# Moving the reciprocal of the softmax sums behind three steps of the router's top-2 chain on VectorE

## The chip, the cores and the metric

The kernel runs on one core of a Trainium2 chip. The metric is the device time of one execution in microseconds (us). The kernel before took 929.47 us as the median of 3 runs (928.41 to 929.69).

## The reference

One block of a network works on a picture of 160 x 160 positions with 64 channels. First comes attention within each of the 160 rows, then a mixture of experts for each position, both with a residual. Cut to what matters:

```
xn   = layernorm(x)                       # over the 64 channels
bias = einsum('bijd,dh->bhij', xn, Wb)    # one table for all rows
q, k, v = xn @ Wq, xn @ Wk, xn @ Wv       # 4 heads of 32
sim  = q k^T * 32**-0.5 + bias, masked
o    = softmax(sim) @ v
x    = x + (o * sigmoid(xn @ Wg)) @ Wo

t    = tokens of x;  tn = layernorm(t)
probs = softmax(tn @ router_w + router_b)         # 8 experts
top_p, top_i = top_k(probs, 2);  top_p /= sum(top_p)
t    = t + sum over the 2 of top_p * (tn @ expert_w[top_i] + expert_b[top_i])
```

## The kernel before, in words

The rows are taken in 40 groups of 4 rows, that is 640 tokens, which are held as 5 slabs of 128. A first phase (some 100 us) normalises x, turns it and builds the bias table. The rest is 40-odd steps, and a step works on several groups at once: `step(n)` does the scores and the softmax of group n, the attention output of group n-1, the second normalisation and the router of group n-2 and the experts of groups n-2 to n-4. Every engine has its own `step`, a list of calls in a fixed order, and runs it in that order; semaphores tie the engines together. Nothing plans the order at run time: an instruction that waits holds up all that stands behind it on its engine.

VectorE's part of a step that bears on the change, with the lines of the profile:

- `row_max(n+1, 1)` (L818) and `logits(n-2)` (L881): the maxima of the next group's scores, and the router's logits, 128 x 40.
- `route(n-2, k)` for k = 1 to 12 (L890 to L902): the choice of the two best experts. Each k is one small instruction on SBUF tiles of 128 x 40 or 128 x 5, and each waits on the semaphore `rt_step` for the k before it. k = 6 is L895 (scalar_tensor_tensor), k = 7 L897 (a reduction), k = 8 L898 and k = 9 L899 (tensor_tensor with both inputs in SBUF), k = 10 L900 (a reduction), k = 11 L901, k = 12 L902.
- `invert(n, ps_m)` (L834): the reciprocal of the softmax sums, 128 x 160, read from the PSUM bank `ps_m`, written to `rinv`. It waits for TensorE's `row_sums` (L1133, L1135).
- `qk_low(n+2, a, 1, 1, ps_o)` (L772): the low half of a key projection, read from the bank `ps_o`.
- then the shares of the experts (L913 to L920), `attention_out` (L856), and so on to the next step's `gated` (L841) and `normed` (L849).

Who takes what from these:

- ScalarE: `rinv_high` (L576) copies `rinv` to 16 bits once `invert` is done; right behind it in ScalarE's list stand `router_exp` (L614), which waits for k = 12, and `exponent(n+1, 0)` (L545).
- GpSimd (POOL): its list has `og_low` twice (L416), `residual` (L442, tile `base`), `rinv_low` (L410, which waits for `rinv_high`) and then `mix_halves` (L428) of the next round. All of these are tensor_tensor instructions on SBUF tiles.
- TensorE: after `scores(n, 0)` it has `project_out` (L1225 to L1227) into `ps_m`, which may not start before `invert` has read that bank (`take(bank, ...)` waits for `rinv_done`), then `project_qk` into `ps_x` (L1066, L1067), then `project_v_rest` into `ps_o` (L1182), which waits until `qk_low` has read that bank. `spread_inverse` (L1144, L1145) uses `rinv` only in the second half of the next step.

Of the kernel before, what the change touches and what calls it, by code (L numbers as in the profile page):

```python
# [37 lines left out]
def need(eng, sem, value):  # L38

    if isinstance(value, int) and value <= 0:  # L40
        return
    eng.wait_ge(sem, value)


def build(nc, x, Wq, Wk, Wv, Wg, Wo, Wb, router_w, router_b, expert_w, expert_b, mask, out):
    with ExitStack() as ctx:
# [10 lines left out]
        ps_m = ctx.enter_context(nc.psum_tensor("ps_m", [P, 512], F32))  # L57
# [162 lines left out]
        def on(g):  # L220

            return not isinstance(g, int) or 0 <= g < GROUPS

        def later(g):

            return on(g) and not (isinstance(g, int) and g == 0)
# [431 lines left out]
        def _(dve):  # L658
# [107 lines left out]
            def qk_low(g, a, k, c, bank):  # L766

                dve.wait_ge(qkh_done[k][c], g + 1)
                for half_ in range(2):
                    need(dve, sa_done[half_], g - 1)  # L770
                cols = slice(CH * c, CH * c + CH)
                dve.scalar_tensor_tensor(out=qk_lo[a][k][:, cols], in0=bank[:, 0:CH], scalar=1.0 / UP,  # L772
                                         in1=qk_hi[a][k][:, cols], op0=ALU.mult, op1=ALU.subtract).then_inc(qkl_done[k][c], 1)
# [39 lines left out]
            def row_max(g, c):  # L813

                slots = 3 - c
                dve.wait_ge(mx_done[c], g + 1)
                need(dve, mt_done[c], g)
                dve.tensor_reduce(negm[c][:, :, 0:slots], psS[:, :, 0:slots * N].rearrange("i h (s j) -> i h s j", s=slots),  # L818
                                  AX.X, ALU.max, negate=True).then_inc(max_done[c], 1)

            def rest_max(g):

                dve.wait_ge(max_done[0], g + 1)
                for c in range(2):
                    need(dve, mt_done[c], g)
                dve.tensor_tensor(am[:, :, :, 0:2],
                                  quad[:].rearrange("p (c k) -> p c k", c=2).unsqueeze(2).broadcast_to([P, 2, H, 2]),
                                  negm[0][:, :, 2:3].unsqueeze(1).broadcast_to([P, 2, H, 2]), ALU.mult).then_inc(am_done, 1)

            def invert(g, bank):  # L830

                dve.wait_ge(sum_done, g + 1)
                need(dve, rl_done, g)
                dve.reciprocal(rinv[:], bank[:, 0:N]).then_inc(rinv_done, 1)  # L834

            def gated(g, a, c, bank):

                dve.wait_ge(at_done[c], g + 1)
                dve.wait_ge(g_evac[c], g + 1)
                need(dve, og_done[c], g)  # L840
                dve.scalar_tensor_tensor(out=ogu[c][:], in0=gate[a][:, CH * c:CH * c + CH], scalar=1.0,  # L841
                                         in1=bank[:, 0:CH], op0=ALU.add, op1=ALU.mult).then_inc(ogu_done[c], 1)

            def normed(g, c, bank):

                dve.wait_ge(ogu_done[c], g + 1)
                dve.wait_ge(rb_done[c], g + 1)
                need(dve, ogl_done[c], g)
                dve.tensor_tensor(og[:, CH * c:CH * c + CH], ogu[c][:], bank[:, 0:CH], ALU.mult).then_inc(og_done[c], 1)  # L849
# [28 lines left out]
            def logits(g, bank):  # L878

                dve.wait_ge(rt_done, g + 1)  # L880
                dve.tensor_tensor(lg[:], bank[:, 0:T * E].rearrange("p (t e) -> p t e", t=T), rb[:], ALU.add).then_inc(lg_done, 1)  # L881

            def route(g, k):

                L, tt, red = lg[:], dve.tensor_tensor, dve.tensor_reduce
                if k == 1:
                    dve.wait_ge(lg_done, g + 1)
                else:
                    dve.wait_ge(rt_step, 12 * g + k - 1)
                if k == 1: i = red(rs[:, 0, :], L, AX.X, ALU.max)  # L890
                if k == 2: i = tt(rt[:, 0], L, wide(rs[:, 0, :]), ALU.is_equal)
                if k == 3: i = tt(rt[:, 1], rt[:, 0], order[:], ALU.mult)
                if k == 4: i = red(rs[:, 1, :], rt[:, 1], AX.X, ALU.max)
                if k == 5: i = tt(rt[:, 2], rt[:, 1], wide(rs[:, 1, :]), ALU.is_equal)
                if k == 6: i = dve.scalar_tensor_tensor(out=rt[:, 3], in0=rt[:, 2], scalar=-FAR, in1=L,  # L895
                                                        op0=ALU.mult, op1=ALU.add)
                if k == 7: i = red(rs[:, 2, :], rt[:, 3], AX.X, ALU.max)  # L897
                if k == 8: i = tt(rt[:, 4], rt[:, 3], wide(rs[:, 2, :]), ALU.is_equal)  # L898
                if k == 9: i = tt(rt[:, 5], rt[:, 4], order[:], ALU.mult)  # L899
                if k == 10: i = red(rs[:, 3, :], rt[:, 5], AX.X, ALU.max)  # L900
                if k == 11: i = tt(rt[:, 6], rt[:, 5], wide(rs[:, 3, :]), ALU.is_equal)  # L901
                if k == 12: i = tt(rs[:, 4, :], rs[:, 2, :], rs[:, 0, :], ALU.subtract)  # L902
                i.then_inc(rt_step, 1)
# [24 lines left out]
            def weigh(g, t, bank):  # L928

                dve.wait_ge(e_done[t], g + 1)  # L930
                dve.wait_ge(rt_tail, 7 * g + 5)

                i = WEIGHED.index(t)
                if i >= 2: dve.wait_ge(mix_step[WEIGHED[i - 2]], 3 * g + 1)
                else: need(dve, mix_step[WEIGHED[i::2][-1]], 3 * (g - 1) + 1)
                dve.scalar_tensor_tensor(out=prod_of(t)[:], in0=bank[:].rearrange("p (e c) -> p e c", e=E), scalar=1.0 / UP,  # L936
                                         in1=coef[:, t, :].unsqueeze(2).broadcast_to([P, E, D]),
                                         op0=ALU.mult, op1=ALU.mult).then_inc(prod_done[t], 1)

            def finish(g, a, bank):  # L940

                dve.wait_ge(cb_done, g + 1)
                dve.wait_ge(base_done, g + 1)
                need(dve, res_stored[a], 8 * g - 8 * a)
                dve.scalar_tensor_tensor(out=res[a][:], in0=bank[:, 0:T * D].rearrange("p (t d) -> p t d", t=T), scalar=1.0 / UP,
                                         in1=base[:], op0=ALU.mult, op1=ALU.add).then_inc(res_done, 1)

            def step(n, a):
                b = 1 - a
                if on(n - 1): gated(n - 1, b, 0, ps_o)  # L950
                if on(n - 4): finish(n - 4, a, ps_m)
                if on(n + 1): rest_max(n + 1)
                if on(n - 1): gated(n - 1, b, 1, ps_x)
                if on(n - 1): normed(n - 1, 0, ps_x)
                if on(n - 1): normed(n - 1, 1, ps_o)
                if on(n - 3): weigh(n - 3, 3, ps_m)
                for k in range(6, 8):
                    if on(n - 3): share(n - 3, k)
                if on(n - 3): weigh(n - 3, 4, ps_o)
                if later(n + 2): qk_low(n + 2, a, 1, 0, ps_m)  # L960
                if later(n + 2): qk_low(n + 2, a, 0, 0, ps_x)
                if on(n + 1): row_max(n + 1, 1)
                if on(n - 2): logits(n - 2, ps_x)
                for k in range(1, 4):
                    if on(n - 2): route(n - 2, k)
                for k in range(4, 7):
                    if on(n - 2): route(n - 2, k)
                if on(n): invert(n, ps_m)
                for k in range(7, 10):
                    if on(n - 2): route(n - 2, k)  # L970
                for k in range(10, 13):
                    if on(n - 2): route(n - 2, k)
                if later(n + 2): qk_low(n + 2, a, 1, 1, ps_o)
                for k in range(1, 3):
                    if on(n - 2): share(n - 2, k)
                if on(n - 1): attention_out(n - 1, b, ps_m)
                for k in range(3, 6):
                    if on(n - 2): share(n - 2, k)
                if on(n - 1): total2(n - 1, b)
                if on(n - 2): weigh(n - 2, 0, ps_m)  # L980
                if on(n - 1): mean2(n - 1, b)
                if later(n + 2): qk_low(n + 2, a, 0, 1, ps_x)
                if on(n + 2): row_max(n + 2, 0)
                if on(n - 1): sumsq2(n - 1, b)
                if on(n - 2): weigh(n - 2, 1, ps_r)

            run_steps(dve, step)


# [337 lines left out]
```

## Time and profile before

| | before |
|---|---|
| median of 3 runs | 929.47 us |
| profiled execution, its own time | 929.69 us |
| its span (first to last instruction) | 927.5 us |
| TensorE busy | 827.3 us, 89% |
| VectorE busy | 764.0 us, 82% |
| GpSimd busy | 641.3 us, 69% |
| ScalarE busy | 485.1 us, 52% |
| mean granted TensorE clock | 0.976 of full |
| one step in the middle of the run | 19.3 us |

"Busy" counts the time in which an engine has an instruction in work; an instruction that has been issued and cannot go on counts too. The time of an execution is some 2 us more than its span. Line numbers are those of the kernel's file.

### The profile page before, as it was taken

How to read it: one execution, taken by the hardware profiler on the slowest of the kernel's cores; microseconds unless marked ns; L12 is line 12 of the kernel's file. 1: busy time of each engine (PE TensorE's matmuls, PEld its weight loads, DVE VectorE, ACT ScalarE, POOL GpSimd, SP SyncE). 2: the span in 40 equal slices, each digit the busy share in tenths (PEclk: the TensorE clock that was granted, in tenths of full speed). 3: DMA queues.
4: the chain of work that ended last, by engine and by line, in shares of the span. 5: the costliest groups of instructions: out<-in, count | busy, mean ns of one | idle time of the engine just before them, and what ended most of it. 6: DMA issues, size and time to landing. Idle time of an engine off the chain costs nothing.

```text
span 927.5 us, 40888 instructions
## 1 busy us (share of the span) xinstructions
PE 827.3 (89%) x15528; PEld 535.3 (58%) x15528; DVE 764.0 (82%) x1813; ACT 485.1 (52%) x1049; POOL 641.3 (69%) x1029
## 2 busy tenths in 40 slices
PE   2999688999999999999999999999999999999743
PEld 1898245656666565655666556565565656655421
DVE  8998435888888888888888888888888888888764
ACT  3886236554555545555455554555545555465410
POOL 6993002667777677776777767777677777777786
PEclk9999989999999999999999999999999999999975
DMA  4563000010110111001110010100100001100000
GB/s 128 184 200 133 12 16 24 24 52 32 39 32 28 42 35 35 28 28 43 35 35 28 28 45 33 35 28 28 49 32 32 28 28 49 35 23 24 16 15 15
DMA packets 32460, 40.82 MB, mean 44 GB/s; under 512 B 6288, under 2 KB 27280, under 8 KB 32400
## 3 DMA queue, kind: packets, MB, share of 16 engines
q1 hardware_dynamic: 31920, 39.95, 13.1%
q8 instruction: 43, 0.70, 0.3%
q14 instruction: 17, 0.14, 0.1%
q10 hardware_dynamic: 480, 0.02, 0.0%
HBM read 13.74 MB, written 6.55 MB: 22 GB/s over the span
## 4 chain that ended last, share of the span: by engine, by line
PE 44%; DVE 26%; issue 17%; POOL 9%; ACT 3%; DMA 0%; DVEq 0%; POOLq 0%; ACTq 0%
PE psS L1102 7%; DVE negm L818 6%; PE psS L1077 4%; POOL ln_s L375 3%; PE ps_o L1159 3%; DVE k_lo L772 2%; PE ps_x L1162 2%; PE ps_x L1159 2%; PE ps_o L1162 2%; PE psS L1109 2%; PE psS L1121 2%; PE ps_m L1234 2%; DVE q_lo L772 2%; POOL xn L378 2%; DVE rt L899 2%
## 5 line engine op out<-in xcount | busy, mean ns | idle before, releaser
L428 POOL TENSOR_TENSOR add<-prod 128x256 f32<-128x256 f32 x160 | 115.9, 725 | 142.3 <-DVE prod L936 142.3
L818 DVE TENSOR_REDUCE negm<-psS 128x12 f16<-128x1920 f32 x80 | 146.0, 1825 | 13.2 <-PE psS L1087 8.0
L375 POOL TENSOR_TENSOR ln_s<-ln_s,half 128x5 f32<-128x5 f32 (+1 forms) x60 | 86.1, 1435 | 39.1 <-DVE ln_s L874 31.0
L433 POOL TENSOR_TENSOR add<-add 128x128 f32<-128x128 f32 x200 | 91.1, 455 | 0.1
L601 ACT ACTIVATE hl<-xn 128x320 f16<-128x320 f32 x40 | 18.8, 470 | 129.5 <-POOL xn L378 129.5
L545 ACT ACTIVATE pt_b<-psS 128x1920 f32<-128x1920 f32 x40 | 70.8, 1770 | 29.8 <-PE psS L1121 29.8
L1077 PE MATMUL psS<-bm,ident 128*128 128x480 f16 (+1 forms) x320 | 68.4, 336 | 8.5 <-ACT pt_a L545 3.1
L435 POOL TENSOR_TENSOR ymix<-add 128x64 f32<-128x64 f32 x200 | 64.7, 323 | 15.7
L416 POOL TENSOR_TENSOR og_lo<-og,og_hi 128x320 f16<-128x320 f32 x80 | 62.5, 799 | 17.6 <-ACT og_hi L582 17.6
L849 DVE TENSOR_TENSOR og<-ogu,ps_x 128x320 f32<-128x320 f32 x40 | 19.5, 488 | 62.3 <-issue 59.5
L1102 PE MATMUL psS<-bt_hi,ident 128*128 128x320 f16 (+1 forms) x320 | 68.5, 337 | 2.3 <-DVE negm L818 2.3
L1102 PE MATMUL psS<-bt_lo,ident 128*128 128x320 f16 (+1 forms) x320 | 68.6, 338 | 0.0
L410 POOL TENSOR_TENSOR rinv_lo<-rinv,rinv_hi 128x160 f16<-128x160 f32 x40 | 19.7, 491 | 59.3 <-ACT rinv_hi L576 59.2
L552 ACT ACTIVATE v_main<-ps_x 128x512 f32<-128x512 f32 x40 | 23.9, 597 | 66.6 <-PE ps_x L1173 66.6
L378 POOL TENSOR_TENSOR xn<-xc,ln_s 128x320 f32<-128x320 f32 (+1 forms) x60 | 54.2, 904 | 5.3 <-POOL ln_s L375 1.1
L936 DVE SCALAR_TENSOR_TENSOR prod<-ps_m,coef 128x512 f32<-128x512 f32 x80 | 54.7, 684 | 2.7 <-PE ps_m L1235 2.5
L595 ACT ACTIVATE sq<-xc 128x320 f32<-128x320 f32 x40 | 18.9, 472 | 72.3 <-POOL xc L394 72.3
L545 ACT ACTIVATE pt_a<-psS 128x1280 f32<-128x1280 f32 x40 | 49.5, 1237 | 3.8 <-PE psS L1111 3.8
L1077 PEld LDWEIGHTS psS<-bm,ident 128*128 128x128 f16 x320 | 27.2, 98 | 38.5 <-ACT pt_a L545 23.8
L834 DVE RECIPROCAL rinv<-ps_m 128x160 f32<-128x160 f32 x40 | 45.8, 1145 | 1.7 <-PE ps_m L1135 1.7
L1102 PEld LDWEIGHTS psS<-bt_lo,ident 128*128 128x128 f16 x320 | 31.7, 99 | 23.7 <-issue 1.0
L772 DVE SCALAR_TENSOR_TENSOR q_lo<-ps_x,q_hi 128x320 f16<-128x320 f32 x80 | 38.5, 482 | 6.8 <-ACT q_hi L530 6.6
(274 smaller groups left out, 2960.9 us busy)
## 6 DMA issues: line engine op xcount, KB each, us to landing
xin<-in_x SPq DMA_DIRECT2D x20, 320.0 KB, 3.0
xs_all<-xs_pair SPq DMA_DIRECT2D x20, 320.0 KB, 2.5
xs_q<-xs_all SPq DMA_DIRECT2D x40, 160.0 KB, 2.1
xs_v<-xs_all SPq DMA_DIRECT2D x40, 160.0 KB, 2.1
xin<-in_x SPq DMA_DIRECT2D x40, 160.0 KB, 2.2
out<-res SPq DMA_DIRECT2D x40, 160.0 KB, 1.9
w_raw<-in_expert_w SPq DMA_DIRECT2D x2, 128.0 KB
eb_raw<-in_expert_b SPq DMA_DIRECT2D x15, 2.0 KB
```

The lines of the kernel that those rows point to most:

```text
L375: pool.tensor_tensor(ln_s[a][:, 3, 0:w], ln_s[a][:, 2, 0:w], half[:, 0:w], ALU.pow).then_inc(own, 1)
L378: pool.tensor_tensor(xn[a][:, 0:w], xc[a][:, 0:w], ln_s[a][:, 3, 0:w].unsqueeze(2).broadcast_to([P, w, D]), ALU.mult).then_inc(own, 1)
L416: pool.tensor_tensor(og_lo[:, cols], og[:, cols], og_hi[:, cols], ALU.subtract).then_inc(ogl_done[c], 1)
L428: pool.tensor_tensor(add1[t % 2][:], prod_of(t)[:, 0:4, :], prod_of(t)[:, 4:8, :], ALU.add).then_inc(mix_step[t], 1)
L433: pool.tensor_tensor(add2[t % 2][:], add1[t % 2][:, 0:2, :], add1[t % 2][:, 2:4, :], ALU.add).then_inc(mix_step[t], 1)
L435: pool.tensor_tensor(ymix[:, t, :], add2[t % 2][:, 0, :], add2[t % 2][:, 1, :], ALU.add).then_inc(mix_step[t], 1)
L545: act.activation(pt[:].rearrange("p h s i -> p h (s i)"), psS[:, :, 0:slots * N], ACT.Exp).then_inc(exp_done[c], 1)
L772: dve.scalar_tensor_tensor(out=qk_lo[a][k][:, cols], in0=bank[:, 0:CH], scalar=1.0 / UP, in1=qk_hi[a][k][:, cols], op0=ALU.mult, op1=ALU.s ...
L818: dve.tensor_reduce(negm[c][:, :, 0:slots], psS[:, :, 0:slots * N].rearrange("i h (s j) -> i h s j", s=slots), AX.X, ALU.max, negate=True) ...
L936: dve.scalar_tensor_tensor(out=prod_of(t)[:], in0=bank[:].rearrange("p (e c) -> p e c", e=E), scalar=1.0 / UP, in1=coef[:, t, :].unsqueeze ...
L1077: mm(psS[:, h, 0:(3 - c) * N], lhsT=ident16[:], rhs=bm3[:, h].rearrange("i s j -> i (s j)")[:, 0:(3 - c) * N], start=True, stop=False)
L1102: mm(psS[:, h, 0:slots * N], lhsT=ident16[:], rhs=part[:, h].rearrange("j s i -> j (s i)")[:, 0:slots * N], start=part is bt3_hi, stop=False)
```

## The change

The call of `invert` in VectorE's step is moved down by one loop: it stood between `route` k = 6 and k = 7, and stands between k = 9 and k = 10. No other engine's list changes, no wait is added or removed, and the instructions and their operands are the same.

```diff
                 for k in range(4, 7):
                     if on(n - 2): route(n - 2, k)
-                if on(n): invert(n, ps_m)
                 for k in range(7, 10):
                     if on(n - 2): route(n - 2, k)
+                if on(n): invert(n, ps_m)
                 for k in range(10, 13):
                     if on(n - 2): route(n - 2, k)
```

## Rows read from the trace of the kernel before

**Rows 1.** The page's chain that ended last: shares of the span by engine.
```profile
PE 44%; DVE 26%; issue 17%; POOL 9%; ACT 3%; DMA 0%; DVEq 0%; POOLq 0%; ACTq 0%
```

**Rows 2.** The chain of waits, 500 to 545 us: start, length, engine, tile, line.
```profile
513.84 0.29 PE ps_o L1182 x8
...
522.74 0.23 DVE og L849
...
532.70 0.50 DVE k_lo L772
533.25 0.30 PE ps_o L1182 x8
```

**Rows 3.** Timeline of VectorE, an ordinary step: start, length, line, operation, shapes.
```profile
509.00 0.37 DVE L892 TENSOR_TENSOR rt<-rt,order 128x40 f32<-128x40 f32 x1
...
509.87 0.68 DVE L895 SCALAR_TENSOR_TENSOR rt<-rt,lg 128x40 f32<-128x40 f32 x1
510.47 1.15 DVE L834 RECIPROCAL rinv<-ps_m 128x160 f32<-128x160 f32 x1
511.53 0.13 DVE L897 TENSOR_REDUCE rs<-rt 128x5 f32<-128x40 f32 x1
511.70 0.41 DVE L898 TENSOR_TENSOR rt<-rt,rs 128x40 f32<-128x40 f32 x1
512.15 0.46 DVE L899 TENSOR_TENSOR rt<-rt,order 128x40 f32<-128x40 f32 x1
512.64 0.20 DVE L900 TENSOR_REDUCE rs<-rt 128x5 f32<-128x40 f32 x1
...
513.10 0.17 DVE L902 TENSOR_TENSOR rs<-rs 128x5 f32<-128x5 f32 x1
513.21 0.49 DVE L772 SCALAR_TENSOR_TENSOR k_lo<-ps_o,k_hi 128x320 f16<-128x320 f32 x1
```

**Rows 4.** Timeline of GpSimd in the same step.
```profile
508.86 0.46 POOL L433 TENSOR_TENSOR add<-add 128x128 f32<-128x128 f32 x1
...
509.67 1.57 POOL L416 TENSOR_TENSOR og_lo<-og,og_hi 128x320 f16<-128x320 f32 x2
511.20 0.86 POOL L442 TENSOR_TENSOR base<-ymix,x 128x320 f32<-128x320 f32 x1
512.06 0.49 POOL L410 TENSOR_TENSOR rinv_lo<-rinv,rinv_hi 128x160 f16<-128x160 f32 x1
```

**Rows 5.** The reduction L893 in all steps: min/median/max in ns.
```profile
L893 DVE TENSOR_REDUCE rs<-rt x40: 194/195/197, 163.2 to 909.5; 128x5 f32<-128x40 f32 x40
```

**Rows 6.** Timeline of VectorE in an odd step.
```profile
529.78 0.71 DVE L895 SCALAR_TENSOR_TENSOR rt<-rt,lg 128x40 f32<-128x40 f32 x1
...
531.65 0.20 DVE L898 TENSOR_TENSOR rt<-rt,rs 128x40 f32<-128x40 f32 x1
```

**Rows 7.** Timeline of GpSimd in the odd step.
```profile
528.90 1.54 POOL L416 TENSOR_TENSOR og_lo<-og,og_hi 128x320 f16<-128x320 f32 x2
530.40 0.85 POOL L442 TENSOR_TENSOR base<-ymix,x 128x320 f32<-128x320 f32 x1
```

**Rows 8.** Timeline of TensorE in the odd step; PEld is a weight load, brackets its idle time.
```profile
531.62 0.12 PEld L1225 LDWEIGHTS ps_m<-w_hi,og_hi 128*128 128x128 f16 x1 [0.24 <-DVE rinv L834]
...
532.24 0.30 PE L1066 MATMUL ps_x<-xs_q,w_hi 128*128 128x320 f16 x1
532.38 0.30 PE L1067 MATMUL ps_x<-xs_q,w_lo 128*128 128x320 f16 x1
```

**Rows 9.** Timeline of ScalarE in the ordinary step.
```profile
513.30 0.21 ACT L614 ACTIVATE rs<-rs 128x5 f32<-128x5 f32 x1 [1.32 <-DVE rs L902]
```

**Rows 10.** L899 in the first and the last of the 32 ordinary steps, VectorE's timeline.
```profile
184.27 0.47 DVE L899 TENSOR_TENSOR rt<-rt,order 128x40 f32<-128x40 f32 x1
...
820.68 0.45 DVE L899 TENSOR_TENSOR rt<-rt,order 128x40 f32<-128x40 f32 x1
```

**Rows 11.** Who waited for whom: total us, times, longest.
```profile
DVE og L849 <- issue: 59.5, 39, 2.4
```

## The prediction

> **What bounds the kernel now.** I read the page's chain first, then the chain of waits through two steps, then the timelines of VectorE and GpSimd side by side in the stretch that the change touches. The page gives the chain mostly to TensorE (44%) and VectorE (26%) [rows 1]. The chain of waits shows how a step of 19.3 us is shared out [rows 2]. TensorE holds it from `project_v_rest` (L1182 at 513.84) to the second product for `normed` (L849 at 522.74), about 8.9 us; VectorE holds it from there to the end of `qk_low` on `ps_o` (L772, 532.70 + 0.50 = 533.20); then TensorE starts the next L1182 at 533.25, 0.05 us later. So whatever VectorE's list gains or loses between L849 and L772 goes into the step one for one. VectorE's 59.5 us of waiting before L849 [rows 11], 1.5 us a step, is slack of VectorE against TensorE in the other half; it does not shield TensorE's start at L1182. The change lies in VectorE's half.
>
> Within it, the small instructions do not all take their own time. A reduction of this chain takes 194 to 197 ns in each of 40 steps [rows 5], and a tensor_tensor of 128 x 40 that nothing disturbs takes 0.20 us (L898 in the odd step [rows 6]). In the ordinary step L898 takes 0.41 us and L899 0.46 us [rows 3]. GpSimd explains both: L898 starts at 511.70 and ends at 512.11, and GpSimd's `base` runs from 511.20 to 512.06; L899 starts at 512.15 and ends at 512.61, and GpSimd's `rinv_lo` runs from 512.06 to 512.55 [rows 3, 4]. The same holds for L892 (ends 509.37, GpSimd's L433 ends 509.32) and for L895: the two `og_lo` run from 509.67 to 511.24, so the first ends near 510.44, and L895, issued at 509.87, ends at 510.55 [rows 3, 4]. In the odd step L895 ends at 530.49, and the second `og_lo` at 530.44 [rows 6, 7]. So a VectorE instruction with two SBUF inputs that meets a GpSimd instruction stands until that one ends, and is over 0.05 to 0.1 us later; one such instruction slips in between two of GpSimd's, and the next one then meets the second. The reciprocal reads PSUM and takes 1.15 us with `og_lo` and `base` beside it [rows 3, 4]; I take it as immune.
>
> **The rule behind it.** The Trainium skill, page "SBUF — State Buffer", section "Who interferes with whom", says the same of pairs: a VectorE instruction with two SBUF inputs contends with a GpSimd instruction that reads SBUF, a reduction never does, and the order of issue decides who stands. The last clause could send part of the bill to GpSimd instead, and its `base` would start behind L898. The trace speaks against more than a trifle: `base` takes 0.86 us here and 0.85 us in the odd step [rows 4, 7], where different VectorE work stands beside it. By the rule the result would be the forecast below with up to 0.1 us a step more.
>
> **The change, step by step**, with times counted from 510.47, the start of the reciprocal before. GpSimd's second `og_lo` then ends at 0.77 (509.67 + 1.57), `base` runs from 0.73 to 1.59 and `rinv_lo` from 1.59 to 2.08 [rows 4]. Before, the reciprocal's 1.1 us covered the second `og_lo` and a third of `base` with an instruction that does not care; k = 8 lost 0.21 us to `base`, k = 9 0.26 us to `rinv_lo`, 0.47 us in all. After:
> - k = 6 ends at 0.08 as now; k = 7 starts 0.04 later, 0.12, as reductions do behind their predecessor (L899's end 512.61, L900's start 512.64), and ends at 0.32.
> - k = 8 starts at 0.35 and stands until `og_lo` ends at 0.77: ends at 0.83. That is 0.28 us lost.
> - k = 9 starts at 0.87. `base` has begun at 0.73, so it stands until 1.59 and ends at 1.65: 0.58 us lost.
> - the reciprocal needs nothing from k = 9 and starts as it does behind k = 6 now, 0.08 us before that one's recorded end (510.47 against 510.55): 1.57. Its sums have been there long, since it has no wait of its own in these steps now. It ends at 2.72.
> - k = 10 starts 1.06 us behind the reciprocal's start, as k = 7 does now (510.47 to 511.53): 2.63. Right behind the reciprocal a reduction's slot is 0.17 us (511.53 to 511.70), then k = 11 takes 0.23 us (half of 512.64 to 513.10) and k = 12 to L772 takes 0.11 us (513.10 to 513.21). L772 starts at 3.14 to 3.16; before it was 2.74 [rows 3].
> - `rinv_lo` is now 1.57 us later, since it waits for the reciprocal, and no longer meets k = 9. That is inside the sum. Its new place, about 3.15 to 3.65, lies beside L772, which reads PSUM, and just before GpSimd's long wait for the next `mix_halves`.
>
> So VectorE reaches and ends L772 0.41 us later. The short way to the same number: from the end of `base` to L772 there were 1.15 us (1.59 to 2.74); now the reciprocal's 1.06 us stand in them in place of k = 9 with its stall (0.49 us, 512.15 to 512.64) and of 0.16 us of gaps.
>
> The other users of `rinv`: TensorE's `project_out` may start 0.06 us behind the reciprocal (it ends at 530.42 + 1.14 = 531.56 in the odd step, and the weight load goes at 531.62 [rows 8]). From there to the end of `project_qk` are 0.90 us (531.62 to 532.38 + 0.14, the pitch of L1066 to L1067). New: 2.72 + 0.06 + 0.90 = 3.68. L1182 needs this and the end of L772, 3.15 + 0.49 = 3.64, plus the 0.06 to 0.14 us that it takes to react (513.62 + 0.08 = 513.70 against 513.84; 533.20 against 533.25). Both paths come out at 3.70 to 3.78, against 3.37 now (513.84): 0.33 to 0.41 us by row, and the L772 path moves by 0.41. The cover of `project_out`, some 0.9 us of idle TensorE, is then used up. ScalarE's `rinv_high` (0.34 us) is over at about 3.1 and k = 12 at 3.2, so `router_exp` goes 0.41 us later than the 513.30 of now [rows 9] and so does the exponent behind it. All that stands between L1182 and L849 moves with L1182, and GpSimd's list, which is fed from VectorE in that half, moves too; its place against k = 6 stays.
>
> **The sum.** 32 of the 40 steps have the ordinary pattern (L899 at 0.45 to 0.47 us, from 184.27 to 820.68 [rows 10]): 32 x 0.41 = 13.1 us. In two odd steps (about 415 and 530 us) GpSimd's work is 0.7 us earlier against VectorE: k = 8 would stand until `base` ends 0.83 us behind the reciprocal's old start (531.25 [rows 7]), k = 9 is free, and L772 comes 0.35 us later: 0.7 us. The first steps have no router or no GpSimd beside it: 0. Of the last three I take 0, within 1 us either way, since there GpSimd's own list is on the chain. Together 13.8 us. On the profiled execution's 929.69 us (its span is 927.5) that is 943.5; the median of the runs shown is 0.2 us lower: 943.3 us.
>
> Ends of the uncertain term: a stall per step between that of the ordinary two instructions before (0.47 us, which would leave the change at nothing) and what I have (0.86 us), and, upward, 0.1 us if `base` starts only behind L898 and 0.1 us for TensorE's reaction. I take 0.41 net because L899 before shows exactly the case of k = 9 after: issued 0.09 us behind the start of a GpSimd instruction, it waited to its end.
>
> **Rivals.**
> - *The chain slips past GpSimd (faster).* If k = 8 and k = 9 did not stand in their new place, the change would move them out of the way of `base` and `rinv_lo` and win the 0.47 us that they lose now: L772 at 2.28, as in the odd step, where it stands at 532.70 - 530.42. Price: 32 x 0.46 = 14.7 us, 915 us. If k = 8 stands and k = 9 passes, L772 comes at 2.57, 32 x 0.17 = 5 us, 924 us. It decides if k = 9 is issued before 0.73, the start of `base`; k = 8 would have to be free of `og_lo` for it. For: L898 is at 0.20 us in the odd step. Against: there GpSimd was idle.
> - *The late reciprocal costs TensorE more (slower still).* `project_out` loses its cover, both paths to L1182 lie within 0.1 us of each other, and each 0.1 us more on it is 3.3 us. With 0.1 to 0.3 us more: 947 to 953 us. For: TensorE waits for `rinv` already in the odd step [rows 8]. Against: it costs 0.06 us there.
> - *Slack takes it (no change).* The 0.41 us would have to be idle time of TensorE between L1182 and L849; the chain of waits shows that stretch full. 929 us. Within 0.2% (1.9 us, about what a measurement of this kernel can tell from nothing) six sevenths of the 13.8 us would have to be gone.
>
> **Chances.** Forecast (slower by 9 to 17 us) 0.68; slower by more than that 0.13; slower by 2 to 9 us, part of it hidden, 0.06; no change 0.05; faster 0.08. That is faster 0.08, within 0.2% 0.05, slower 0.87. The range: 938 us (0.26 us a step, two thirds of the effect) to 949 us (0.6 us a step), which takes in the pushed `base` and a slower TensorE start.
>
> **What would show it.** VectorE's timeline after: L898 near 0.5 us and L899 near 0.8 us in the ordinary step, L895 unchanged, the reciprocal about 1.6 us behind the end of L895's slot, `rinv_lo` behind L902 and meeting nothing, L772 to L1182 unchanged at 0.1 us, steps of 19.7 us. I am wrong if L899 takes 0.20 us there, if the place of `og_lo` and `base` against L895 has moved, or if the steps stay at 19.3 us with these stalls in them.

## The result, and the profile after

The changed kernel takes 945.18 us (median of 4 runs, 943.13 to 945.79) against 928.95 us for the kernel before in the same comparison (4 runs, 928.41 to 929.69). The ratio is 1.0167 with a 95% interval of 1.0153 to 1.018: slower by 1.7%, 16 us. The forecast was 943.3 us in a range of 938 to 949. The profiled execution of the changed kernel took 944.0 us, 14.3 us more than that of before (929.69); its span is 941.9 us. Its granted TensorE clock is 0.976 of full, as before.

The timeline of VectorE in an ordinary step of the changed kernel (start, length, line, operation; the answer to [rows 3]):

```profile
515.26 0.20 DVE L894 TENSOR_TENSOR rt<-rt,rs 128x40 f32<-128x40 f32 x1
515.49 0.68 DVE L895 SCALAR_TENSOR_TENSOR rt<-rt,lg 128x40 f32<-128x40 f32 x1
516.20 0.20 DVE L897 TENSOR_REDUCE rs<-rt 128x5 f32<-128x40 f32 x1
516.43 0.49 DVE L898 TENSOR_TENSOR rt<-rt,rs 128x40 f32<-128x40 f32 x1
516.95 0.78 DVE L899 TENSOR_TENSOR rt<-rt,order 128x40 f32<-128x40 f32 x1
517.66 1.15 DVE L834 RECIPROCAL rinv<-ps_m 128x160 f32<-128x160 f32 x1
518.72 0.13 DVE L900 TENSOR_REDUCE rs<-rt 128x5 f32<-128x40 f32 x1
518.89 0.20 DVE L901 TENSOR_TENSOR rt<-rt,rs 128x40 f32<-128x40 f32 x1
519.12 0.17 DVE L902 TENSOR_TENSOR rs<-rs 128x5 f32<-128x5 f32 x1
519.23 0.49 DVE L772 SCALAR_TENSOR_TENSOR k_lo<-ps_o,k_hi 128x320 f16<-128x320 f32 x1
```

GpSimd in the same stretch of the changed kernel (the answer to [rows 4]):

```profile
515.29 1.57 POOL L416 TENSOR_TENSOR og_lo<-og,og_hi 128x320 f16<-128x320 f32 x2
516.83 0.85 POOL L442 TENSOR_TENSOR base<-ymix,x 128x320 f32<-128x320 f32 x1
519.25 0.49 POOL L410 TENSOR_TENSOR rinv_lo<-rinv,rinv_hi 128x160 f16<-128x160 f32 x1 [1.57 <-ACT rinv_hi L576]
```

Read the two together. The second `og_lo` ends at 516.86, and L898 ends at 516.92; `base` ends at 517.68, and L899 at 517.73. L898 and L899 took 0.41 and 0.46 us before and take 0.49 and 0.78 us now. From the start of L895 to the start of L772 there are 3.74 us (515.49 to 519.23); before there were 3.34 (509.87 to 513.21). `rinv_lo` now starts with L772, which reads PSUM, and holds up nothing.

### The profile page after: what moved, and what is told of

It is laid out like the page before. It is cut to its first block, busy times and chain, and to the rows that moved or that the text cites. A ratio compares the mean times of both kernels' runs of the same rounds, so it can differ in the third digit from the quotient of the medians.

```text
span 941.9 us, 40888 instructions
## 1 busy us (share of the span) xinstructions
PE 823.1 (87%) x15528; PEld 536.0 (57%) x15528; DVE 780.6 (83%) x1813; ACT 485.2 (52%) x1049; POOL 641.3 (68%) x1029
## 4 chain that ended last, share of the span: by engine, by line
PE 45%; DVE 29%; issue 15%; POOL 7%; ACT 2%; DVEq 0%; DMA 0%; POOLq 0%; ACTq 0%
PE psS L1102 7%; DVE negm L818 6%; DVE rinv L834 5%; PE psS L1077 5%; PE ps_o L1159 3%; POOL ln_s L375 3%; DVE rt L895 3%; PE ps_x L1159 2%; PE ps_o L1162 2%; PE ps_x L1162 2%; DVE rt L898 2%; DVE q_lo L772 2%; POOL xn L378 2%; PE psS L1109 2%; DVE rt L892 2%
## 5 line engine op out<-in xcount | busy, mean ns | idle before, releaser
L601 ACT ACTIVATE hl<-xn 128x320 f16<-128x320 f32 x40 | 18.8, 470 | 129.5 <-POOL xn L378 129.5
L1077 PE MATMUL psS<-bm,ident 128*128 128x480 f16 (+1 forms) x320 | 68.4, 336 | 7.4 <-ACT pt_a L545 3.3
L1225 PE MATMUL ps_m<-w_hi,og_hi 128*128 128x64 f16 x200 | 28.1, 208 | 51.3 <-DVE rinv L834 46.1
L849 DVE TENSOR_TENSOR og<-ogu,ps_x 128x320 f32<-128x320 f32 x40 | 19.5, 489 | 63.3 <-issue 60.5
L1225 PEld LDWEIGHTS ps_m<-w_hi,og_hi 128*128 128x128 f16 x200 | 24.0, 128 | 58.6 <-DVE rinv L834 31.3
L595 ACT ACTIVATE sq<-xc 128x320 f32<-128x320 f32 x40 | 18.8, 471 | 72.1 <-POOL xc L394 72.1
L1077 PEld LDWEIGHTS psS<-bm,ident 128*128 128x128 f16 x320 | 27.2, 98 | 36.9 <-ACT pt_a L545 22.2
L576 ACT ACTIVATE rinv_hi<-rinv 128x160 f16<-128x160 f32 x40 | 13.5, 337 | 67.0 <-DVE rinv L834 67.0
```

The source lines that it names most:

```text
L1077: mm(psS[:, h, 0:(3 - c) * N], lhsT=ident16[:], rhs=bm3[:, h].rearrange("i s j -> i (s j)")[:, 0:(3 - c) * N], start=True, stop=False)
L1225: mm(o, lhsT=og_hi[:, t:TG:T], rhs=w_hi[:, O0:O0 + D], start=True, stop=False)
```

## The experiments

Four questions were put to the chip: is it GpSimd's work beside k = 8 and k = 9; what kind of GpSimd work; which of the waits behind it carries the loss into the step; and can the same mechanism be used to win.

### GpSimd's work taken away, in both orders

```diff
-                cols = slice(CH * c, CH * c + CH)
+                cols = slice(CH * c, CH * c + 1)
                 pool.tensor_tensor(og_lo[:, cols], og[:, cols], og_hi[:, cols], ALU.subtract).then_inc(ogl_done[c], 1)
...
-                pool.tensor_tensor(base[:], ymix[:], x1[a][:], ALU.add).then_inc(base_done, 1)
+                pool.tensor_tensor(base[:, 0, 0:1], ymix[:, 0, 0:1], x1[a][:, 0, 0:1], ALU.add).then_inc(base_done, 1)
```

small_pool_early has this in the order before, small_pool_late in the changed order. Both leave all but one column of `og_lo` (in each half) and of `base` out of the result; the rest of the two tiles is set to zero once, at the start (lines not shown).

> The order before (reciprocal behind k = 6), with GpSimd's two og_low and its residual cut to one column each, so the rest of og_lo and base stays zero and is left out of the result. Theory A (VectorE's two-SBUF-input instructions stand behind GpSimd's, and the moved reciprocal lost its cover): L895, L898 take about 0.2 us, L772 starts some 0.9 us earlier in a step, TensorE at L1182 about as much; 33 steps x 0.87 = 29 us less than before, about 900 us. Theory B (the late reciprocal itself costs, through project_out on TensorE): says nothing of this kernel alone beyond the same work taken away.

> The changed order (reciprocal behind k = 9) with the same GpSimd work cut (rest of og_lo and base left out). Theory A: with nothing of GpSimd beside k = 8 and k = 9 the place of the reciprocal is worth nothing: within 2 us of small_pool_early, L898 and L899 0.20 us each. Theory B: the reciprocal still ends 0.7 us or more later in the step than in small_pool_early, so some 14 us over it.

Measured: 896.77 us in the early order (ratio to before 0.9658, 0.9642 to 0.9674) and 893.05 us in the late one (0.9616, 0.96 to 0.9632). With GpSimd's work gone the late reciprocal no longer costs 16 us; it wins 3.7. Theory B, which had expected a loss of 14 us between these two, falls here. Theory A stands, but it had expected no more than 2 us between them, and 900 us for the early order. (The test of theory B is a mild one: with k = 7 to k = 9 at 0.20 us each, the late reciprocal starts only 0.70 us later in the step, not 1.57.) VectorE's timeline of small_pool_early shows what was missed:

```profile
495.90 0.20 DVE L898 TENSOR_TENSOR rt<-rt,rs 128x40 f32<-128x40 f32 x1
496.14 0.20 DVE L899 TENSOR_TENSOR rt<-rt,order 128x40 f32<-128x40 f32 x1
496.37 0.20 DVE L900 TENSOR_REDUCE rs<-rt 128x5 f32<-128x40 f32 x1
496.60 0.39 DVE L901 TENSOR_TENSOR rt<-rt,rs 128x40 f32<-128x40 f32 x1
```

GpSimd's timeline of the same kernel:

```profile
496.44 0.49 POOL L410 TENSOR_TENSOR rinv_lo<-rinv,rinv_hi 128x160 f16<-128x160 f32 x1 [1.60 <-ACT rinv_hi L576]
```

`rinv_lo` still stands there. It follows the early reciprocal into the chain and meets L901 (0.39 us, ends at 496.99, `rinv_lo` at 496.93). In the late order it comes behind the chain: L901's mean over the 40 steps is 200 ns there and 322 ns in the early order. So the same move costs 0.4 us a step with `og_lo` and `base` beside it, and wins some 0.1 us without.

### A GpSimd instruction that reads nothing

```diff
-                pool.tensor_tensor(base[:], ymix[:], x1[a][:], ALU.add).then_inc(base_done, 1)
+                pool.tensor_tensor(bscr[:, 0, 0:1], ymix[:, 0, 0:1], x1[a][:, 0, 0:1], ALU.add)
+                pool.memset(kept2[:], 0.0)
+                pool.memset(base[:], 0.0).then_inc(base_done, 1)
```

The lines that make the two scratch tiles `kept2` and `bscr` are not shown. `base` is zero here, so the kernel leaves the residual and the mix out of its result.

> The changed order, with GpSimd's residual replaced by a one-column add and two memsets (128x512 and 128x320 fp32, together about 0.85 us), which write SBUF and read none; base is zero, so the residual and the mix are left out of the result. If only a GpSimd instruction that reads SBUF holds up VectorE: L899 takes 0.20 us, L772 comes 0.57 us earlier than in the changed kernel, 33 steps, about 925 us. If any GpSimd instruction does: L899 stays near 0.8 us (or near the end of a memset) and the time near 940 us.

Measured: 922.82 us, ratio to before 0.994 (0.992 to 0.996). An ordinary step takes 19.11 us, 0.57 us less than in the changed kernel, as expected; the whole is 2 us under the 925. VectorE's and GpSimd's timelines of this kernel (its lines stand 4 further down, so k = 8 is L902 and k = 9 L903):

```profile
507.54 0.49 DVE L902 TENSOR_TENSOR rt<-rt,rs 128x40 f32<-128x40 f32 x1
508.06 0.20 DVE L903 TENSOR_TENSOR rt<-rt,order 128x40 f32<-128x40 f32 x1
508.18 1.15 DVE L838 RECIPROCAL rinv<-ps_m 128x160 f32<-128x160 f32 x1
```

```profile
508.05 0.53 POOL L445 MEMSET kept<- 128x512 f32 x1
508.51 0.36 POOL L446 MEMSET base<- 128x320 f32 x1
```

k = 9 is issued 0.01 us behind the start of a 0.53 us memset and takes 0.20 us. GpSimd is about as busy as with `base`, but its memsets read nothing from SBUF, and VectorE does not stand. That agrees with the clause of the Trainium skill ("SBUF — State Buffer", section "Who interferes with whom") by which a VectorE instruction with two SBUF inputs contends only with a GpSimd instruction that reads SBUF.

### The reciprocal moved up by one, and on behind the whole chain

```diff
-                for k in range(4, 7):
+                for k in range(4, 6):
                     if on(n - 2): route(n - 2, k)
                 if on(n): invert(n, ps_m)
+                for k in range(6, 7):
+                    if on(n - 2): route(n - 2, k)
```

> From the kernel before, the reciprocal moved up by one, in front of k = 6. Theory A read as 'GpSimd's ends release VectorE': k = 6 then stands until the second og_lo ends, k = 8 until base ends (512.06 in the ordinary step), k = 9 until rinv_lo ends (512.55), and k = 10 starts where it does now: within 2 us of the kernel before, with L895 near 0.4 us, not 0.68. If what counts is only how early the reciprocal is done: 0.4 us a step less, 915 us.

Measured: 929.02 us, ratio 1.0001 (0.999 to 1.0013). Against GpSimd's `base` the reciprocal starts 0.7 us sooner than before (1.45 us ahead of it at 510.19, and 0.73 us before), and nothing is won. VectorE's timeline shows where it goes back:

```profile
508.74 1.15 DVE L834 RECIPROCAL rinv<-ps_m 128x160 f32<-128x160 f32 x1
509.81 0.47 DVE L895 SCALAR_TENSOR_TENSOR rt<-rt,lg 128x40 f32<-128x40 f32 x1
510.31 0.20 DVE L897 TENSOR_REDUCE rs<-rt 128x5 f32<-128x40 f32 x1
510.55 0.56 DVE L898 TENSOR_TENSOR rt<-rt,rs 128x40 f32<-128x40 f32 x1
511.13 0.41 DVE L899 TENSOR_TENSOR rt<-rt,order 128x40 f32<-128x40 f32 x1
```

L895 has shrunk from 0.68 to 0.47 us and L898 has grown from 0.41 to 0.56 us, since each ends with GpSimd's instruction beside it and not by its own length (the second `og_lo` ends at 510.23, L895 at 510.28; `base` ends at 511.05, L898 at 511.11).

recip_last is the changed kernel with the reciprocal moved on behind k = 12:

```diff
-                if on(n): invert(n, ps_m)
                 for k in range(10, 13):
                     if on(n - 2): route(n - 2, k)
+                if on(n): invert(n, ps_m)
```

> The reciprocal moved on behind k = 12. k = 8 and k = 9 stand behind og_lo and base as in the changed kernel; L772 would start 3.30 us behind the old place of the reciprocal (3.15 in the changed kernel, 2.74 before). Theory A with VectorE's list alone: 0.56 us a step over before, 33 steps, 948 us. Theory B (project_out has no cover left): the reciprocal ends at 3.37, TensorE needs 0.06 + 0.90 us from there, so L1182 at 4.33 against 3.37 before: 0.96 us a step, 961 us.

Measured: 971.45 us, ratio 1.0462 (1.0444 to 1.0479), more than either theory had. An ordinary step is 20.05 or 20.23 us (19.25 or 19.29 before), which is 0.87 us more: between the two prices, near theory B's 0.96. By the trace theory B's mechanism is at work here: from `project_out` (431.08 in the step from 427.0, 0.06 us behind the end of the reciprocal) to `max_scores` (L1077, 433.18) TensorE's products start one behind the other without a wait, while in the changed kernel the weight load of L1077 still waits 0.44 us for ScalarE's exponent, which takes up the delay. VectorE's path is nearly as long, since L856 ends at 432.68, 0.06 us ahead of the product that needs it (432.74); no run parts the two. Over 33 steps the 0.87 us make 29 us of the 43. The rest is in 8 of these steps, which take 21.5 to 21.8 us. The stretches of two ordinary steps with such a one between them, of recip_last (length, busy time of each engine with its count, granted clock of TensorE in the third column from the end, DMA share, GB/s):

```profile
427.00:447.10 20.10, 18.26 (x371) 11.70 (x369) 17.65 (x42) 10.36 (x24) 14.36 (x25) 1.00 0.10 33
447.10:468.80 21.70, 19.61 (x370) 12.16 (x368) 17.85 (x41) 10.51 (x24) 14.40 (x25) 0.92 0.09 30
468.80:488.80 20.00, 18.16 (x369) 11.61 (x366) 17.59 (x41) 10.36 (x24) 14.26 (x25) 1.00 0.10 33
```

Inside the slow one, by shorter stretches:

```profile
449.00:451.00 2.00, 0.36 (x24) 0.16 (x12) 1.90 (x5) 0.00 (x0) 0.31 (x1) 1.00 0.00 0
451.00:453.00 2.00, 1.66 (x25) 1.01 (x25) 1.66 (x6) 1.62 (x4) 0.49 (x1) 0.64 0.00 0
453.00:455.00 2.00, 2.00 (x9) 0.73 (x6) 0.83 (x4) 1.36 (x5) 0.00 (x0) 0.51 0.31 82
455.00:460.00 5.00, 5.00 (x104) 3.36 (x103) 4.76 (x8) 0.47 (x1) 3.37 (x4) 1.00 0.19 66
```

TensorE stands idle for 1.97 us in front of `project_out`, waiting for the reciprocal, and then runs some 3.5 us at about half its clock (0.51: the 1.2 GHz level). 8 x 1.5 us = 12 us. Why these 8 and not the others stays open: see the last section.

### Which wait carries it: `qk_low` moved alone, and with two more moves

klo_over_rinvlo, from the kernel before, moves only L772, which reads PSUM, to the place where `rinv_lo` runs:

```diff
-                for k in range(7, 10):
+                for k in range(7, 9):
+                    if on(n - 2): route(n - 2, k)
+                if later(n + 2): qk_low(n + 2, a, 1, 1, ps_o)
+                for k in range(9, 10):
                     if on(n - 2): route(n - 2, k)
...
-                if later(n + 2): qk_low(n + 2, a, 1, 1, ps_o)
```

> From the kernel before, only VectorE's qk_low on ps_o (L772, reads PSUM) moved up between k = 8 and k = 9, where GpSimd's rinv_lo runs. k = 9 is then free (0.20 us instead of 0.46). Theory C, as the prediction had it (the end of L772 releases TensorE at L1182 and so the step): L1182 0.87 us earlier, 33 steps, 900 us. Theory D (what ends last is attention_out, L856, behind router_exp, and the exponent behind k = 12): k = 12 ends at about the same time as now, so L856 and the exponent do not move: 926 to 930 us.

Measured: 931.83 us, ratio 1.0031 (1.0018 to 1.0044). Theory C would have had 900 us and falls; theory D had 926 to 930 us, 2 us too low. The stall of k = 9 is gone and `project_v_rest` (L1182) starts 0.7 us earlier in the step, yet the step is not shorter. VectorE's and TensorE's timelines of this kernel (TensorE's lines stand 2 further down here, so the experts' L1234 is L1236):

```profile
530.74 0.48 DVE L772 SCALAR_TENSOR_TENSOR k_lo<-ps_o,k_hi 128x320 f16<-128x320 f32 x1
531.14 0.18 DVE L899 TENSOR_TENSOR rt<-rt,order 128x40 f32<-128x40 f32 x1
...
532.27 0.17 DVE L913 TENSOR_SCALAR rs<-rs 128x5 f32<-128x5 f32 x1 [0.27 <-ACT rs L614]
532.47 0.19 DVE L914 RECIPROCAL rs<-rs 128x5 f32<-128x5 f32 x1
532.65 0.49 DVE L856 SCALAR_TENSOR_TENSOR x<-ps_m,xin 128x320 f32<-128x320 f32 x1
```

```profile
533.20 0.39 PE L1236 MATMUL ps_m<-w_hi,xs 128*128 128x512 f16 x1 [0.60 <-DVE x L856]
```

TensorE now waits 0.60 us a few instructions later: for L856, which has to read `ps_m` before the experts' product may be written there, and which stands in VectorE's list behind L913, and L913 behind ScalarE's `router_exp`. Behind that stands one more wait, of `max_scores` (L1077, here L1079) for ScalarE's `exponent`. ScalarE's list has the exponent behind `router_exp` too. The weight loads of the kernel before and of this one:

```profile
515.19 0.53 PEld L1077 LDWEIGHTS psS<-bm,ident 128*128 128x128 f16 x4 [0.54 <-ACT pt_a L545]
```

```profile
533.92 0.53 PEld L1079 LDWEIGHTS psS<-bm,ident 128*128 128x128 f16 x4 [0.61 <-ACT pt_a L545]
```

Counted from the start of L895, `max_scores` starts at 5.35 us before, at 5.38 in klo_over_rinvlo and at 5.75 in the changed kernel (515.22, 533.95 and 521.24), and the next L895 follows 13.9 us behind it in all three. L1182 starts at 3.97, 3.19 and 4.51, and the step does not go with it.

klo_act_x1 moves L856 and the exponent out of the way of `router_exp` as well:

```diff
-                if on(n - 2): router_exp(n - 2)
                 if on(n + 1): exponent(n + 1, b, 0)
+                if on(n - 2): router_exp(n - 2)
...
+                if on(n - 1): attention_out(n - 1, b, ps_m)
                 for k in range(1, 3):
                     if on(n - 2): share(n - 2, k)
-                if on(n - 1): attention_out(n - 1, b, ps_m)
```

> klo_over_rinvlo with two more moves: ScalarE's exponent(n+1, 0) in front of router_exp, and VectorE's attention_out (L856) in front of the shares of the experts (L913, L914). Theory D: with all three out of the way TensorE can start its max_scores (L1077) some 0.5 us or more earlier, and VectorE's own list is the bound again: 0.35 to 0.5 us a step less, 912 to 918 us. Theory C: the same as klo_over_rinvlo.

Measured: 907.55 us, ratio 0.9759 (0.9739 to 0.9779), and once more beside the next one:

> klo_act_x1 once more, beside klo_act_x1_late on the same chip: 907 to 909 us, 2.2 to 2.4% under the kernel before.

907.53 us, ratio 0.9758 (0.9735 to 0.9782). That is 2.4% faster than the kernel before and 4.0% faster than the changed one by the medians, with three calls moved and no work changed. It is 4 us better than the best that theory D had expected (912 to 918 us). Its steps are 18.8 us. The exponent and L856 were moved together, on top of L772, so these runs do not show what each of the three is worth. Counted from L895, `max_scores` starts at 4.42 or 4.63 us here, 0.7 to 0.9 us earlier than before, and the step is only 0.5 us shorter: something else ends last now, and what it is was not looked for. L856 in its VectorE timeline needs no answer of `router_exp` any more (k = 12, L856, then L913):

```profile
522.50 0.17 DVE L902 TENSOR_TENSOR rs<-rs 128x5 f32<-128x5 f32 x1
522.67 0.49 DVE L856 SCALAR_TENSOR_TENSOR x<-ps_m,xin 128x320 f32<-128x320 f32 x1
523.08 0.16 DVE L913 TENSOR_SCALAR rs<-rs 128x5 f32<-128x5 f32 x1
```

### The change made to the faster kernel

```diff
-                if on(n): invert(n, ps_m)
                 for k in range(7, 9):
                     if on(n - 2): route(n - 2, k)
-                if later(n + 2): qk_low(n + 2, a, 1, 1, ps_o)
                 for k in range(9, 10):
                     if on(n - 2): route(n - 2, k)
+                if on(n): invert(n, ps_m)
+                if later(n + 2): qk_low(n + 2, a, 1, 1, ps_o)
```

> The change made to klo_act_x1 (907.6 us) instead of to the kernel before: the reciprocal behind k = 9, qk_low on ps_o right behind it. Here attention_out (L856) stands close behind project_out, at 2.82 us behind the start of the reciprocal. By VectorE's list alone k = 8 and k = 9 cost 0.41 us a step again, 14 us, 921 us. By TensorE's: the reciprocal ends 1.57 us later, project_out (0.63 us and some 0.2 us to its last result) can hold L856 only until about 3.6, 0.8 us later than now, 33 steps: 26 us, 934 us. Theory D expects the second, since L856 is what ends last.

Two calls move here, the reciprocal and `qk_low`. Measured: 948.20 us, ratio 1.0194 (1.0169 to 1.0219) to the kernel before: 40.7 us over klo_act_x1, more than both prices (14 and 26 us). VectorE's timeline:

```profile
539.89 0.49 DVE L898 TENSOR_TENSOR rt<-rt,rs 128x40 f32<-128x40 f32 x1
540.41 0.79 DVE L899 TENSOR_TENSOR rt<-rt,order 128x40 f32<-128x40 f32 x1
541.12 1.14 DVE L834 RECIPROCAL rinv<-ps_m 128x160 f32<-128x160 f32 x1
542.19 0.42 DVE L772 SCALAR_TENSOR_TENSOR k_lo<-ps_o,k_hi 128x320 f16<-128x320 f32 x1
542.53 0.17 DVE L900 TENSOR_REDUCE rs<-rt 128x5 f32<-128x40 f32 x1
542.74 0.52 DVE L901 TENSOR_TENSOR rt<-rt,rs 128x40 f32<-128x40 f32 x1
...
543.47 0.49 DVE L856 SCALAR_TENSOR_TENSOR x<-ps_m,xin 128x320 f32<-128x320 f32 x1
```

`rinv_lo` runs from 542.72 to 543.21 here, since L772 no longer stands behind the chain but ahead of k = 10, and L901 meets it: 0.52 us instead of 0.20. The stalls of the three are 0.29, 0.59 and 0.32 us, 1.2 us, against 0.22 us for L898 alone in klo_act_x1 (0.42 us there). L856 starts 3.91 us behind the old place of the reciprocal (538.96 + 0.60), against 2.82: 1.09 us, which is what the step has grown by (18.77 to 19.86). `project_out` had its last product under way at 542.90, so it did not hold L856. My expectation had picked TensorE's wait, and the price came from VectorE's stalls again.

## Why the prediction was right, and where it was not

- *VectorE stands behind GpSimd, and the reciprocal is immune.* Shown: L898 and L899 end 0.05 to 0.06 us behind `og_lo` and `base`, and the reciprocal takes 1.14 to 1.16 us in all places. Taking the GpSimd work away takes the loss away (small_pool_late), and GpSimd memsets of together about the same length, which read no SBUF, hold up nothing (base_memset).
- *The sizes.* k = 8 was to end at 0.83 and k = 9 at 1.65 on the prediction's clock, whose zero is 0.60 us behind the start of L895. They end at 0.83 and 1.64 (516.92 and 517.73 against 516.09). The reciprocal starts at 1.57 as said. L772 starts at 3.14. The ordinary step went from 19.25 to 19.29 us to 19.64 to 19.70: 0.40 us for 0.41.
- *Both paths to L1182 tie.* TensorE's waits before `project_out` and before `project_v_rest`, in the changed kernel (total us, times, longest):

```profile
PE ps_m L1225 <- DVE rinv L834: 46.1, 38, 2.6
...
PEld ps_o L1182 <- DVE k_lo L772: 5.6, 21, 0.3
```

  The idle time has moved from L1182 to `project_out`, as said: before, L1182's weight loads had waited 19.6 us in 21 places for L772, and those of `project_out` next to nothing for the reciprocal (3.1 us in 4). In 15 of 38 steps, mostly every other one, TensorE reacts to the reciprocal in 0.23 us and not in 0.06 (518.81 to 519.04), and L1182 then comes 0.16 us later. The step is not longer for it, since `max_scores` still starts at 5.75 us.
- *The step that failed: what releases the step.* The prediction had the end of L772 release TensorE at L1182 and "whatever VectorE's list gains or loses between L849 and L772 goes into the step one for one". klo_over_rinvlo shows that this is not so: with L772 early the step stays. The time goes into the step through k = 12 (L902), ScalarE's `router_exp`, and what stands behind that: L856 on VectorE, and last the exponent, for which `max_scores` waits (0.54 us before, in a stretch that the prediction had called full). That the number came out all the same was luck in this one step: the change moved k = 12 and L772 by the same 0.41 us. The prediction did list `router_exp` and the exponent as 0.41 us later, but not as what releases the step. The chain of waits had named L772 [rows 2]; the waits for L856 and the exponent lay close behind it.
- *The count of odd steps was mis-sized.* I took two, as before, and there are ten in the profiled execution of the changed kernel (from 377.6 to 772.9 us, mostly every second step). Such a step takes 20.33 us and the next 19.22, together 0.19 us more than two ordinary ones (2 x 19.68), 1.9 us in ten pairs, where the two pairs of before had cost 0.4 us: 1.5 us more. From the first ordinary step to the last one the profiled executions differ by 14.8 us (L895 from 182.00 to 818.40 before, from 180.29 to 831.46 now), which is 33 times 0.40 and this 1.5, to within 0.1 us. The last five steps add 1.3 us, where the prediction had 0 within 1 us either way. Against this the profiled execution of the changed kernel reached its first router step 1.7 us earlier (162.01 against 163.68), ahead of anything that the change touches; two executions of one kernel, klo_act_x1, differ by as much there (163.8 and 162.0). So the 14.3 us between the profiled executions are partly chance, and the 16.2 us of the medians are what the steps give. In an odd step k = 5 comes too late. VectorE's and GpSimd's timelines of the changed kernel there:

```profile
495.77 0.48 DVE L894 TENSOR_TENSOR rt<-rt,rs 128x40 f32<-128x40 f32 x1
496.29 0.71 DVE L895 SCALAR_TENSOR_TENSOR rt<-rt,lg 128x40 f32<-128x40 f32 x1
```

```profile
495.41 1.54 POOL L416 TENSOR_TENSOR og_lo<-og,og_hi 128x320 f16<-128x320 f32 x2
```

  In the ordinary step L894 is issued at 515.26, 0.03 us ahead of `og_lo` at 515.29, and takes 0.20 us; here it is issued 0.36 us behind it and stands. By these rows an order of issue that hangs on 0.03 us makes the two patterns. What moves GpSimd forward against VectorE in these steps was not tried and stays open.

## What to carry to other kernels

When a long instruction on one engine moves, ask what it stood beside. In this kernel a VectorE instruction that reads PSUM (the reciprocal, `qk_low`) is the right partner for GpSimd's tensor_tensor work, and short VectorE instructions with two SBUF inputs are the wrong one; lay the two timelines side by side and see whose end each short instruction shares. And the wait that the chain names can be one of several that lie close together: before moving what it names, look at the next instructions of the waiting engine and what those need.

## What the hardware showed that I had not expected

- Between two GpSimd instructions issued back to back one VectorE instruction slips in, and GpSimd is not seen to pay for it: `base` takes 0.85 us in the changed kernel, where L898 slips in at its start, and 0.86 us in the kernel before [rows 4].
- An instruction with a single SBUF input can stand too: L913 (tensor_scalar, 128 x 5, fp32) has a mean of 458 ns in recip_last, where `rinv_lo` meets it (L913 at 451.60 for 0.46 us, `rinv_lo` from 451.55 to 452.04), against 167 ns in the kernel before.
- In 8 steps of recip_last TensorE ran at half clock for about 3.5 us behind the idle stretch in front of `project_out`, and such a step was 1.5 us longer. The length of that stretch does not tell which steps these are: 1.97 us (until 451.34) and 1.78 us (until 799.39) were followed by a granted clock of 0.50 to 0.51, while 1.97 us (until 411.02 and 575.09) and 1.77 us (until 431.08) were followed by 1.00. What decides stays open.
